# Gated delta-rule scan: layer norm and alpha/beta of all chunks in a stage ahead of the token loop, decayed state in PSUM

### What does this kernel compute?

```python
x = x + attn_a(layernorm(x), ...)      # x: (32, 256, 128) float32; this part is changed
x = x + ffn(layernorm(x), ...)         # the rest is unchanged
x = x + attn_b(layernorm(x), ...)
x = x + ffn(layernorm(x), ...)

def attn_a(x, Wq, Wk, Wv, Walpha, Wbeta, A_log, dt_bias, Wgate, Wout, rms_w):   # H = 16, D = 8
    q = l2norm((x @ Wq).reshape(b, s, H, D)) / sqrt(D)
    k = l2norm((x @ Wk).reshape(b, s, H, D))
    v = (x @ Wv).reshape(b, s, H, D)
    dt = softplus(x @ Walpha + dt_bias)
    alpha = exp(-exp(A_log) * dt)
    beta = sigmoid(x @ Wbeta)
    def step(state, inp):                   # once per token, 256 times
        q_t, k_t, v_t, a_t, b_t = inp
        state = a_t[..., None, None] * state
        stored = einsum('bhij,bhj->bhi', state, k_t)
        delta = b_t[..., None] * (v_t - stored)
        state = state + einsum('bhi,bhj->bhij', delta, k_t)
        return state, einsum('bhij,bhj->bhi', state, q_t)
    out = rms_norm(scan(step)) * rms_w
    return (out * silu(x @ Wgate)) @ Wout
```

### What does the change do?

Layer norm, the transposes of x and the alpha/beta projection of all 16 chunks are done in one stage ahead of the loop, with double buffers; the normalisation goes from VectorE to ScalarE, and the transposed x of all chunks is kept in SBUF. The alpha/beta arithmetic, before 16 times on 64 elements per partition, is done once on 1024, in buffers that the loop uses later. GpSimd's small product of alpha and beta goes to VectorE. The tables of slots and steps are rewritten for what is left. The decayed state is written to and read from a PSUM bank in place of SBUF.

```diff
-PREP_SLOT = dict(
-    stats0=0, stats1=1, stats2=2, stats3=3, aggr0=4, aggr1=5, aggr2=6, aggr3=7, xn0=12, xn1=13, xn2=14, xn3=15,
-    ab_scan=24, z=25, minus_z=26, minus_abs_z=27, z_pos=29, v_scan=32, u_plus_2=33, u_rec=34, beta_den=35, minus_beta=36,
-    s=37, s2=38, h15=39, h13=41, h11=42, h9=43, k_unit=44, h7=45, h5=46, h3=47, k_scan=48, log1p=49, dt=50,
-    decay_log=51, gate_log=52, q_unit=56, q_scan=60)
+PREP_SLOT = dict(k_unit=28, k_scan=30, v_scan=34, q_unit=48, q_scan=52, gate_log=60)
...
-PREP_ACT_STEP = dict(rstd_log=2, rstd=2, xT=4, k_sq=5, q_sq=6, u=7, beta_exp=7, v_rows=7, k_relu=8, k_log=9, k_rinv=10,
-                     gate_abs=10, gate_exp=11, q_relu=11, gate_ln=12, q_log=12, q_rinv=13, alpha=13, gate_sig=14, gate_rows=15)
+PREP_ACT_STEP = dict(k_sq=1, q_sq=2, k_relu=3, k_log=4, k_rinv=6, q_relu=7, q_log=10, q_rinv=11, gate_abs=12, gate_exp=13,
+                     gate_ln=14, gate_sig=15, gate_rows=15)
...
-PREP_POOL_STEP = dict(beta_v=11, minus_alpha_beta=14, k_scaled=14, gate=15)
+PREP_POOL_STEP = dict(k_scaled=7, beta_v=12, gate=15)
...
-        decayed = sb("decayed", [P, SD])
+        decayed = ps_t
...
+        NA = NC * TC * HL
+        spare = [prod[0][:, :, :, :].rearrange("p t r d -> p (t r d)"), prod[1][:, :, :, :].rearrange("p t r d -> p (t r d)"),
+                 sq[:, :, :].rearrange("p t d -> p (t d)")]
+        aS = spare[0][:, 0:2 * NA]
+        z, u, urec, s1, s2, poly, polyb, zp, dtt, eb = (
+            spare[n // 4][:, NA * (n % 4):NA * (n % 4) + NA].rearrange("p (n h) -> p n h", h=HL) for n in range(2, 12))
+        z_abs, u2, dlog, eb1 = u, urec, dtt, eb
...
+        def xT(c):
+            return raw.w[c // (NC // 2)][:, :, :].rearrange("p e f -> p (e f)")[:, W * (c % (NC // 2)):W * (c % (NC // 2)) + W]
...
+            pool.wait_ge(ab_dve, ab_at(AB_DVE, "minus_alpha_beta"))
...
+            def turn(c):
+                pe.wait_ge(normed, c + 1)
+                if c >= 2:
+                    pe.wait_ge(xT_kept, c - 1)
+                for q in range(Q):
+                    ins = nc.tensor.transpose((ps_t, ps_k)[c % 2][:, P * q:P * q + P], xn[c % 2][:, q, :], ident[:, :])
+                ins.then_inc(turned, 1)
+
+            def project_ab(c):
+                g = c // GA
+                pe.wait_ge(xT_kept, c + 1)
+                if c == 0:
+                    pe.wait_ge(wab_ready, 32 + 4)
+                for l in range(4):
+                    ins = nc.tensor.matmul(ps_ab[g][:, P * (c % GA):P * (c % GA) + P], wab[:, l, :],
+                                           xT(c).rearrange("p (q l b) -> p l q b", q=Q, l=4)[:, l, :, :],
+                                           start=(l == 0), stop=(l == 3))
+                ins.then_inc(ab_sums, 1)
...
+            for c in range(NC + 1):
+                if c < NC:
+                    turn(c)
+                if c >= 1:
+                    project_ab(c - 1)
+            pe.wait_ge(weights, 16 * 4)
             prep(0, 0)
-            gates(0, 0)
+            pe.wait_ge(ab_dve, ab_at(AB_DVE, "ab_scan3"))
             k_norm(0, 0)
             q_norm(0, 0)
...
+            def measure_rows(c):
+                act.wait_ge(measured, c + 1)
+                nc.scalar.activation(lnv[c % 2][:, :], mv[c % 2][:, :, 1], ACT.Ln, bias=eps_ln[:, :]).then_inc(scaled, 1)
+                act.wait_ge(scaled, 2 * c + 1)
+                nc.scalar.activation(rstd[c % 2][:, :], lnv[c % 2][:, :], ACT.Exp, scale=-0.5).then_inc(scaled, 1)
+
+            def normalise(c):
+                act.wait_ge(shifted, c + 1)
+                if c >= 2:
+                    act.wait_ge(turned, c - 1)
+                for q in range(Q):
+                    ins = nc.scalar.activation(xn[c % 2][:, q, :], xin[c % GA][:, q, :], ACT.Identity,
+                                               bias=shift[c % 2][:, q:q + 1], scale=rstd[c % 2][:, q:q + 1])
+                ins.then_inc(normed, 1)
+
+            def keep_xT(c):
+                act.wait_ge(turned, c + 1)
+                nc.scalar.activation(xT(c), (ps_t, ps_k)[c % 2][:, :], ACT.Copy).then_inc(xT_kept, 1)
+
+            def ab(name):
+                aview = aS.rearrange("p (n r) -> p n r", r=2 * HL)
+
+                def did(what):
+                    act.wait_ge(ab_dve, ab_at(AB_DVE, what))
+
+                if name == "beta_exp":
+                    did("ab_scan3")
+                    ins = nc.scalar.activation(eb, aview[:, :, HL:2 * HL], ACT.Exp, scale=-1.0)
+                elif name == "z_abs":
+                    did("z")
+                    ins = nc.scalar.activation(z_abs, z, ACT.Abs)
+                elif name == "u":
+                    act.wait_ge(ab_act, ab_at(AB_ACT, "z_abs"))
+                    ins = nc.scalar.activation(u, z_abs, ACT.Exp, scale=-1.0)
+                elif name == "z_pos":
+                    ins = nc.scalar.activation(zp, z, ACT.Relu)
+                else:
+                    did("decay_log")
+                    ins = nc.scalar.activation(alpha[:, :, :], dlog, ACT.Exp)
+                ins.then_inc(ab_act, 1)
+
+            for c in range(NC + 2):
+                if c < NC:
+                    measure_rows(c)
+                if 1 <= c <= NC:
+                    normalise(c - 1)
+                if c >= 2:
+                    keep_xT(c - 2)
+            for name in AB_ACT[:-1]:
...
+            def measure(c):
+                v = nc.vector
+                dve.wait_ge(x_in[c % GA], 64 * (c // GA + 1))
+                if c >= 2:
+                    dve.wait_ge(measured, c - 1)
+                    dve.wait_ge(shifted, c - 1)
+                for q in range(Q):
+                    ins = v.bn_stats(st[c % 2][:, q, :], xin[c % GA][:, q, :])
+                ins.then_inc(stats_seen, 1)
+                dve.wait_ge(stats_seen, c + 1)
+                for q in range(Q):
+                    ins = v.bn_aggr(mv[c % 2][:, q, :], st[c % 2][:, q, :])
+                ins.then_inc(measured, 1)
+
+            def shift_rows(c):
+                dve.wait_ge(scaled, 2 * c + 2)
+                nc.vector.scalar_tensor_tensor(shift[c % 2][:, :], mv[c % 2][:, :, 0], -1.0, rstd[c % 2][:, :],
+                                               ALU.mult, ALU.mult).then_inc(shifted, 1)
...
+                    ins = v.reciprocal(beta[:, :, :], eb1)
...
+            for c in range(NC + 3):
+                if c < NC:
+                    measure(c)
+                if 1 <= c <= NC:
+                    shift_rows(c - 1)
+                if c == 2:
                     dve.wait_ge(per_head, 16 * 2 * HG)
                     dve.wait_ge(neg_a_exp, 1)
                     nc.vector.tensor_scalar(neg_a[:, :], neg_a[:, :], -1.0, None, ALU.mult).then_inc(neg_a_ready, 1)
                     dve.wait_ge(neg_a_ready, 1)
+                if c >= GA + 2 and c % GA == 2:
+                    ab(f"ab_scan{c // GA - 1}")
+            for name in AB_DVE[4:-1]:
+                ab(name)
+            for name in PREP:
+                if name == "gate_log":
+                    ab("minus_alpha_beta")
...
-                    v.tensor_tensor(states[:, t, :], decayed[:, :], outer[:, :], ALU.add).then_inc(state_ready, 1)
+                    v.tensor_tensor(states[:, t, :], decayed[:, 0:SD], outer[:, :], ALU.add).then_inc(state_ready, 1)
```

More of the change, by code:

```diff
@@ L52 @@
 POST_POOL = list(POST_POOL_STEP)
-PREP_PE = ["xT", "ab", "k", "q", "v", "g", "k_norm", "q_norm"]
+PREP_PE = ["k", "q", "k_norm", "q_norm", "v", "g"]
+GA = 4
+AB_DVE = ["ab_scan0", "ab_scan1", "ab_scan2", "ab_scan3", "z", "beta_den", "beta", "u_plus_2", "u_rec", "s", "s2", "h15", "h13", "h11", "h9", "h7", "h5", "h3",
+          "log1p", "dt", "decay_log", "minus_alpha_beta"]
+AB_ACT = ["beta_exp", "z_abs", "u", "z_pos", "alpha"]
 POST_PE = ["o_norm", "out"]
@@ L117, in scan @@
         q_bias = sb("q_bias", [P, 1])
-        wk, wq, wv, wg, wab, wout = (sb(n, [P, E]) for n in ("wk", "wq", "wv", "wg", "wab", "wout"))
+        wk, wq, wv, wg, wout = (sb(n, [P, E]) for n in ("wk", "wq", "wv", "wg", "wout"))
+        wab = sb("wab", [P, 4, E])
+        wab_in = sb("wab_in", [P, HG, 2 * HL])
         rmsw = sb("rmsw", [P, 1])
@@ L122, in scan @@
         neg_a = sb("neg_a", [P, HL])
-        xin = [sb(f"xin{p}", [P, Q, E]) for p in range(2)]
+        xin = [sb(f"xin{p}", [P, Q, E]) for p in range(GA)]
         xres = [sb(f"xres{p}", [P, Q, E]) for p in range(2)]
         x1 = [sb(f"x1_{p}", [P, Q, E]) for p in range(2)]
[L128 to L144, removed]
+        st = [sb(f"st{p}", [P, Q, 6]) for p in range(2)]
+        mv = [sb(f"mv{p}", [P, Q, 2]) for p in range(2)]
+        lnv, rstd, shift = ([sb(f"{n}{p}", [P, Q]) for p in range(2)] for n in ("lnv", "rstd", "shift"))
+        xn = [sb(f"xn{p}", [P, Q, E]) for p in range(2)]
+        ksq, qsq, kE, qE, gln, glog, gsig, gR, vS = (
+            sb(n, [P, W]) for n in ("ksq", "qsq", "kE", "qE", "gln", "glog", "gsig", "gR", "vS"))
```

(181 more changed lines are left out.)

47 lines of the change are left out of this document (6 added, 41 removed).

### What did one profiled run look like?

One profiled execution on the slowest core, in us unless ns is written; L12 is line 12 of the kernel. 1 busy time (PEld: TensorE's weight loads), 2 busy tenths in 40 slices (PEclk: granted clock), 3 DMA queues, 4 the chain that ended last, 5 costly groups with the idle time before them and its releaser, 6 DMA issues. The chain is left out here.

```text
span 2415.4 us, 52034 instructions
## 1 busy us (share of the span) xinstructions
PE 1676.2 (69%) x16780; PEld 1354.7 (56%) x16780; DVE 1913.8 (79%) x4976; ACT 1431.0 (59%) x3721; POOL 1351.2 (56%) x1494
## 2 busy tenths in 40 slices
PE   4576766667645589994788888888886459999000
PEld 2454454445435268883677777777775427887000
DVE  7999999999978957775899999999984877777121
ACT  5676666667632357772578777787774227777000
POOL 3555454545520065553688888888872025553774
PEclk8677777788765589996899999999995559999555
DMA  1001000000242023341112111222114102333222
GB/s 28 14 14 27 14 27 14 25 16 18 75 116 61 0 68 82 81 78 51 39 50 55 50 53 52 55 54 54 51 30 115 34 14 75 81 80 72 73 79 57
DMA packets 188965, 122.58 MB, mean 51 GB/s; under 512 B 24320, under 2 KB 177824, under 8 KB 188704
## 3 DMA queue, kind: packets, MB, share of 16 engines
q1 hardware_dynamic: 154016, 75.18, 11.2%
q0 software_dynamic: 17408, 35.69, 6.5%
q10 hardware_dynamic: 17280, 8.40, 1.2%
HBM read 66.22 MB, written 44.04 MB: 46 GB/s over the span
## 5 line engine op out<-in xcount | busy, mean ns | idle before, releaser
L1039 POOL DMA_INDIRECT ffn_xs<-normed,ffn_tokeni x288 | 274.5, 953 | 479.4 <-DVE posi L1390 281.6
L1828 POOL TENSOR_TENSOR att_pl<-att_p,att_ph 128x384 f16<-128x384 f32 x512 | 463.8, 924 | 101.5 <-ACT att_ph L2049 92.9
L323 POOL TENSOR_TENSOR sq<-states,qS 128x256 f32<-128x256 f32 x256 | 250.9, 980 | 307.1 <-DVE states L733 306.1
L543 ACT ACTIVATE decayed<-states,alpha 128x64 f32<-128x64 f32 x1024 | 272.2, 336 | 178.1 <-DVE states L733 176.5
L379 PE MATMUL bank<-sq,ident 128*128 128x128 f32 x1024 | 249.8, 415 | 97.2 <-POOL sq L323 97.2
L2146 DVE TENSOR_REDUCE att_mx<-bank 128x3 f32<-128x384 f32 x512 | 276.1, 549 | 51.6 <-PE bank L1885 48.8
L2046 ACT ACTIVATE att_p<-bank 128x384 f32<-128x384 f32 x512 | 251.7, 492 | 100.8 <-PE bank L1922 74.4
L1224 ACT ACTIVATE ffn_h<-bank,b_cols 128x256 f32<-128x256 f32 x576 | 226.8, 475 | 128.7 <-PE bank L1134 115.7
L379 PEld LDWEIGHTS bank<-sq,ident 128*128 128x128 f32 x1024 | 219.8, 239 | 130.7 <-POOL sq L323 104.5
L2049 ACT ACTIVATE att_ph<-bank 128x384 f16<-128x384 f32 x512 | 252.2, 493 | 0.0
L1147 PE MATMUL bank<-w_h,ffn_hh 128*128 x1152 | 225.0, 223 | 15.5 <-DVE ffn_hl L1409 4.9
(11 more groups left out here) (330 smaller groups left out, 5130.7 us busy)
## 6 DMA issues: line engine op xcount, KB each, us to landing
slots<-ffn_ys SPq DMA_DIRECT2D x144, 128.0 KB
ffn_x_all<-x SPq DMA_DIRECT2D x16, 512.0 KB, 4.7
normed<-ffn_xn ACTq DMA_DIRECT2D x32, 256.0 KB, 2.3
att_qz<-att_qp SPq DMA_DIRECT2D x256, 32.0 KB
ffn_xs<-normed,ffn_tokeni POOLq DMA_INDIRECT x288
xin<-in_x SPq DMA_DIRECT2D x64, 64.0 KB, 2.0
xres<-in_x SPq DMA_DIRECT2D x64, 64.0 KB, 2.0
x<-x SPq DMA_DIRECT2D x64, 64.0 KB, 1.8
```

What stands on the lines that cost most here:

```text
L323: nc.gpsimd.tensor_tensor(sq[:, t, :].rearrange("p (h i j) -> p h i j", h=HL, i=D), states[:, t, :].rearrange("p (h i j) -> p h i j", h=HL ...
L543: ins = nc.scalar.activation(decayed[:, 64 * h:64 * h + 64], states[:, (t - 1) % TC, 64 * h:64 * h + 64], ACT.Copy, scale=alpha[p][:, t, h ...
L1039: pool.indirect_dma_start(xs[j % AHEAD][:, r, :], None, A["normed"], bass.IndirectOffsetOnAxis(ap=tokeni[:, BR * j + r:BR * j + r + 1], ax ...
L1828: nc.gpsimd.tensor_tensor(pl[:, h % RP, :], p32[:, h % RP, :], ph[:, h % RP, :], ALU.subtract).then_inc(low_done, 1)
```

### How fast was the old version?

| | before |
|---|---|
| median of 3 runs | 2417.82 us (2416.37 to 2418.6) |
| the profiled execution: its own time, its span | 2417.11 us, 2415.4 us |
| the loop's first VectorE instruction | at 28.19 us |
| first statistics of two successive chunks | at 399.89 and 441.15 us |
| the stretch 27.5 to 441 us (413.5 us): VectorE, ScalarE, GpSimd busy | 384.0, 279.8, 215.5 us |
| the loop's last addition to the state | at 678.95 us |

### What did the forecast say?

VectorE's four dependent instructions per token were taken to set the loop's pace, 29.5 of a chunk's 41.3 us. Fifteen chunks save 97 less 5, 92 us; the front stage loses 63; net 29 us faster, 2389 us, between 2364 and 2413.

### What happened to the run time?

Run time stayed within half a per cent, up by 0.23%.

The changed kernel takes 2422.59 us (median of 21 runs, 2419.33 to 2426.19), the kernel before 2416.81 us (21 runs, 2414.03 to 2419.08). The ratio is 1.0023, 95% interval 1.0016 to 1.003: slower by 0.23%. The profiled execution has a span of 2422.7 us (before 2415.4).

What follows compares the result with a forecast made beforehand.

Steps and rivals of the forecast that it cites:

- The step that failed: Token loop: waits for the decayed state, 17.9/16 or 1.1 us per chunk, vanish because ScalarE's side work is thinned out.
- the forecast gain of 29 us: Whole kernel: 92 us saved in the loop against 63 us lost ahead of it, net 29 us faster, 2389 us.
- The price of the front stage: Ahead of the loop: layer norm and 1024-wide alpha/beta make the loop start near 91 instead of 28 us, 63 us lost.
- The loop's other terms: Loop, saved per chunk: normalising 1.0 us, statistics 0.4, load wait 1.2, reciprocals 0.7, alpha/beta transpose 0.5, small ones 0.1.
- the wait for the load: Token loop: waiting for the load leaves VectorE's path, 19.4/16 or 1.2 us saved per chunk.
- the 5 us allowed for the PSUM read: Token loop: reading the decayed state from PSUM may cost the dependent chain a little, 5 us in all.
- The standstills behind GpSimd: Loop: four VectorE stalls during 1.26 us GpSimd instructions cost 3.5 us per chunk; PSUM and moved side work return 1.5 us.
- The forecast's slower case: Stalls stay, front pipeline near 3.5 us a chunk, PSUM read 50 ns per token: about 2424 us; chance of slower 0.10.

### Why was the prediction wrong?

**The main cause of the outcome.** The change costs 64.3 us ahead of the loop and would have won some 93 us in it, but a longer wait takes back 35 of them. ScalarE's new table puts the square of k at step 1 of a chunk. The k projection stands in TensorE's order behind the sums of the chunk before, and isn't ready until about 6.3 us into the chunk (434.4 us, chunk start 428.11). ScalarE stops in front of it, and the next decayed state, of which VectorE needs one about every 1.87 us, stands behind it: VectorE waited 35.2 us in 14 waits of up to 2.9 us. With the squares of k and q moved to step 3, and the two instructions that follow the square of k by one step, VectorE waited 0.3 us, and the kernel took 2381.74 us, 0.989 of the time of before on the same chip (0.9873 to 0.9907), against 1.0023 for the change as it is. With the k projection moved ahead of the sums on TensorE instead, it took 2388.64 us, 0.9919.

**The step that failed.** The prediction booked 1.1 us per chunk (17.9 us in all) as saved because waits for the decayed state would end, on the ground that ScalarE's side work was thinned out to about one instruction per token. The count is right, but these waits didn't come from the amount of side work. In the kernel before, too, they came once per chunk and stood behind the square of k, then at step 5, in front of which ScalarE waited for the k projection. One of them, ScalarE then VectorE:

```profile
413.99 0.60 ACT L465 ACTIVATE ksq<-bank 128x512 f32<-128x512 f32 x1 [1.85 <-PE bank L353]
```

```profile
415.64 0.42 DVE L733 TENSOR_TENSOR states<-decayed,outer 128x256 f32<-128x256 f32 x1 [1.25 <-ACT decayed L543]
```

The change moved the square to step 1, and its input came later still against its place: ScalarE stood in front of it 50.1 us in all, before 27.4 us. Instead of going, VectorE's wait grew from 17.9 to 35.2 us: an error of 35 us, more than the forecast gain of 29 us. It could have been worked out from the program and the trace before: in the changed code the k projection comes behind the last quarter of the sums, these can't start before GpSimd's product of the last token, and the 16 matmuls of a quarter took 4.09 us in the kernel before; step 1 comes after 3 us.

**The price of the front stage, 63 us, was right** (64.3 us). From the first statistics at 6.7 us the layer norm of 16 chunks lasted until 53.7 us (51 forecast). It went at 2.44 us per chunk, with a longer gap at every fourth, set by ScalarE: two small instructions 0.43 us from the start of the first to that of the normalisations, four normalisations 1.53 us to the start of the copy, one copy 0.48 us to the next chunk. Alpha/beta took 30 us up to the decay (32 forecast): a reciprocal of 1024 elements took 6.55 us (6.6 forecast), most of the other wide instructions 1.26 us from start to start (1 forecast).

**The loop's other terms were right in sum, partly by luck.** With the squares moved, the loop lasts from 91.79 to 649.82 us, 558.0 us, against 651.2 us before: 93.2 us saved, 92 forecast. A chunk fell from 41.26 to 35.19 us. One term was read too high: the wait for the load was taken as 19.4/16, 1.2 us per chunk, but 6.65 us of the 19.4 stand ahead of the loop, in front of the first statistics; in the loop it was 12.8 us, 0.85 per chunk. The 5 us too many were cancelled by the 5 us allowed for the PSUM read, which weren't needed.

**The standstills behind GpSimd: right in size, and PSUM did it all.** The forecast was that VectorE stands still 3.5 us per chunk while long GpSimd instructions run, and that PSUM and new places for side work give 1.5 us of it back. An estimate from the traces, by what VectorE's instructions took beyond their usual 0.42 us (0.21 us for the polynomial of alpha), gives 3.6 us per chunk before, 3.7 us with the new slots and the decayed state in SBUF, and 2.0 us with it in PSUM. In run times, putting the decayed state back in SBUF cost 20 us in the kernel as it stands (2433.67 us, 1.0105 of before) and 25 us, 1.67 us per chunk, once the ScalarE wait is gone. The cost allowed for the PSUM read, 5 us, isn't there: the addition takes 420 ns from PSUM and 427 from SBUF, and the chain's instructions start 0.46 us apart in both. The Trainium skill, "Perfetto Trace Analysis", section "Optimizing Scalar/DVE Operations", gives VectorE about 65 ns more overhead on PSUM than on SBUF; as an estimate from that page, 256 additions would have cost 17 us. This trace, with one of two operands in PSUM, does not show it.

**The front stage by itself brings nothing.** With the squares at step 3 and the decayed state in SBUF, the stage and the new slots alone took 2416.09 us, 0.9995 of the time of before (0.9985 to 1.0005). What they take out of the loop they pay for in front of it; the 1.1% by which the kernel with the squares moved is faster goes with the PSUM buffer. No run put that buffer alone into the kernel before, so whether it gains as much there is not shown.

**The forecast's slower case** was given as 2424 us, near the measured 2422.59 us, but that is luck: it rests on standstills that stay, a front pipeline at 3.5 us and a dear PSUM read, none of which happened, and worked out from the prediction's own figures these three add 22, 14 and 8 us to 2389, which is about 2433 us.

### What carries over to other kernels?

Where side work is placed between the instructions of a dependent chain, check for each piece not only whether its engine has room but when its input is ready on the other engine: an engine that takes its instructions in program order and stops in front of it holds up the chain's next link too, and here two steps in a table were worth 1.3%. When a wait of the chain is to be removed, look first at what the engine that is waited for was itself waiting for: here the trace before already showed the same instruction in front of the same wait. Work moved out of a loop into a stage where nothing hides it must be priced at full length; here the move alone was worth nothing. One operand in PSUM freed a two-operand VectorE instruction from a busy GpSimd, at no cost of its own that these traces show.

### What did the runs show of the hardware?

- VectorE's product or addition of two SBUF operands and GpSimd's product exclude each other in both directions. The one that comes second waits: in the kernel before, GpSimd started first (423.76 us) and the outer product took 1.51 us in place of 0.41; in the changed kernel the outer product started first (429.06 us, GpSimd 429.09), and GpSimd's product took 1.53 us in place of 1.26. The addition from PSUM ran beside that product at full speed (429.52 us, 0.42 us), and VectorE's sum with one input beside GpSimd's product with the query (428.57 us, 0.45 us; GpSimd 428.16 to 429.12).
- ScalarE's decayed state of 64 columns took a little less with PSUM as its destination than with SBUF: mean 303 against 336 ns. The Trainium skill, "ScalarE: Activation LUTs", section "Step-by-step: what each stage is for", says that PSUM is the faster destination, and the trace agrees.
